# Layer 0's softmax denominators: logarithm, exponential and a Newton step in place of a reciprocal

### What is the reference?

```python
xn = _group_norm(xf, gn_w, gn_b)
qkv = jnp.einsum('oc,bct->bot', qkv_w, xn) + qkv_b[None, :, None]
qkv = qkv.reshape(b * HEADS, 3 * c // HEADS, T)      # 8 images x 8 heads, 32 channels, T = 1024
q, k, v = jnp.split(qkv, 3, axis=1)
weight = jnp.einsum('bct,bcs->bts', q * scale, k * scale)
weight = jax.nn.softmax(weight.astype(jnp.float32), axis=-1)
h = jnp.einsum('bts,bcs->bct', weight, v)            # softmax divides by the sum of the exponentials
h = jnp.einsum('oc,bct->bot', proj_w, h.reshape(b, c, T)) + proj_b[None, :, None]
```

### Which lines change?

ScalarE writes the logarithm of the denominators into a scratch tile (the last two token tiles of `t_tok`, which are free at that time) and then the exponential of its negative. For the units within an image these stand after the exponentials of slots 2 and 3, for the last unit ahead of the copy of its values. VectorE waits for the denominators at slot 2, and at slot 4 makes one Newton step out of two operations, whose sign the product in `outputs` takes back. The bound on the lengths of q and k under which no row maxima are subtracted is lowered from 50 to 30. In the last stage (`routing`) two semaphores are merged, and the first 2 pieces of the result are loaded by the SyncE queue instead of the first 4, the rest by GpSimd's.

```diff
 STEPS = len(SHIFTS)
 PIECES = 2 * B
 P_RING = 8
+FIRST = 2
 
 LOADS = 4
 UNITS = 2 * HG
...
 STORES = 2 * 16
 TILES = ((("k", 0), ("q", 0), ("k", 1), ("q", 1)),
          (("k", 0), ("k", 1), ("q", 0), ("q", 1)))
-SAFE_LENGTH = 50.0 / QK_SCALE
-MAIN_STEPS = 40
+SAFE_LENGTH = 30.0 / QK_SCALE
+MAIN_STEPS = 44
 GN_STEPS = 14
 WO_BANKS = 4, 6, 5, 7
 V_BANKS = 0, 1, 4, 6
...
             pass
         xn_lo = sb("xn_lo", [P, KC, T], F32R)
         t_tok = sb("t_tok", [P, TT, C])
+        guess = t_tok[:, TT - 2:TT, :].rearrange("p t c -> p (t c)")
 
         w0_in, w1_in = (a[:].rearrange("p k n -> p (k n)")[:, 0:KC * 3 * C].rearrange("p (k o) -> p k o", k=KC)
                         for a in (dacc, h_sb))
...
                     q0 = u // HG * HALF
                     act.activation(h_sb[:, u % HG, q0:q0 + HALF], ps[:, 6, :], ACT.Copy).then_inc(pv_copied, 1)
 
+                def guess_log(u):
+
+                    if u == 0:
+                        act.wait_ge(stored, it * STORES + STORES)
+                    act.wait_ge(den_mm, it * UNITS + u + 1)
+                    act.activation(guess, ps[:, 7, :], ACT.Ln).then_inc(guess_ln, 1)
+
+                def guess_inverse(u):
+                    act.wait_ge(guess_ln, it * UNITS + u + 1)
+                    act.activation(guess, guess, ACT.Exp, scale=-1.0).then_inc(guess_inv, 1)
+
                 for n in range(2, NS):
                     exponential(it, n)
-                    if n % SLOTS == 1 and n > SLOTS:
-                        take_values(n // SLOTS - 1)
+                    if n > SLOTS:
+                        u, slot = divmod(n, SLOTS)
+                        if slot == 1:
+                            take_values(u - 1)
+                        if slot == 2:
+                            guess_log(u - 1)
+                        if slot == 3:
+                            guess_inverse(u - 1)
+                guess_log(UNITS - 1)
+                guess_inverse(UNITS - 1)
                 take_values(UNITS - 1)
 
                 def take_tokens(half, banks):
...
 
 
             def invert(it, u):
-                dve.wait_ge(den_mm, it * UNITS + u + 1)
-                main.add(dve.reciprocal(rec[:], ps[:, 7, :]))
+
+                dve.wait_ge(guess_inv, it * UNITS + u + 1)
+                main.add(dve.tensor_tensor(rec[:], ps[:, 7, :], guess, ALU.mult))
+                main.settle(it)
+                main.add(dve.scalar_tensor_tensor(rec[:], rec[:], 2.0, guess, ALU.subtract, ALU.mult))
 
             def outputs(it, u):
                 main.settle(it)
                 q0 = u // HG * HALF
                 h = h_sb[:, u % HG, q0:q0 + HALF]
                 dve.wait_ge(pv_copied, it * UNITS + u + 1)
-                dve.tensor_tensor(h, h, rec[:], ALU.mult).then_inc(h_done, 1)
+                dve.scalar_tensor_tensor(h, h, -1.0, rec[:], ALU.mult, ALU.mult).then_inc(h_done, 1)
 
             def back(it, ahead):
                 main.n = 0
...
 
                 for n in range(NS):
                     u, kt, s = n // SLOTS, n % SLOTS // 2, n % 2
-                    if n % SLOTS == 0 and u:
+                    if n % SLOTS == 2 and u:
+                        dve.wait_ge(den_mm, it * UNITS + u)
+                    if n % SLOTS == 4 and u:
                         invert(it, u - 1)
                     if n % SLOTS == 6 and u:
                         outputs(it, u - 1)
...
             sp.dma_start(cst[:], consts).then_inc(r_in, 16)
             sp.dma_start(gt[:].rearrange("p t e -> p (t e)"), gates).then_inc(r_in, 16)
             sp.dma_start(ew[:], experts.rearrange("e (k p) o -> p e k o", p=P)).then_inc(w_in, 16)
-            sp.wait_ge(rank_ready, 1)
+            sp.wait_ge(ranks_act, 2)
             sp.wait_ge(route_ready, 1)
             sp.dma_start(table, route[:].rearrange("p a n -> p (a n)")).then_inc(table_out, 16)
 
             sp.wait_ge(added, 16 * E)
-            for q in range(P_RING // 2):
+            for q in range(FIRST):
                 sp.dma_start(t_in[:, q], t3_rows[q]).then_inc(first_in[q], 16)
             for q in range(PIECES):
                 b, half = divmod(q, 2)
...
```

More of the change, by code:

```diff
@@ L258, in images @@
         den_mm = sem("den_mm")
+        guess_ln = sem("guess_ln")
+        guess_inv = sem("guess_inv")
         pv_copied = sem("pv_copied")
@@ L1420, in routing @@
         scanned = sem("scanned")
-        shift_ready = sem("shift_ready")
-        rank_ready = sem("rank_ready")
+        ranks_act = sem("ranks_act")
         route_ready = sem("route_ready")
@@ L1434, in routing @@
         added = sem("added")
-        first_in = [sem(f"first_in{i}") for i in range(P_RING // 2)]
+        first_in = [sem(f"first_in{i}") for i in range(FIRST)]
         fin_mm = sem("fin_mm")
@@ L1506, in _ @@
             pool.wait_ge(added, 16 * E)
-            for q in range(P_RING // 2, PIECES):
+            for q in range(FIRST, PIECES):
                 if q >= P_RING:
@@ L1550, in _ @@
             for q in range(PIECES):
-                if q < P_RING // 2:
+                if q < FIRST:
                     pe.wait_ge(first_in[q], 16)
                 else:
-                    pe.wait_ge(rows_or_piece_in[q % P_RING], 16 * ((q - P_RING // 2) // P_RING) + 32)
+                    pe.wait_ge(rows_or_piece_in[q % P_RING], 16 * ((q - FIRST) // P_RING) + 32)
                 for kc in range(KC):
@@ L1572, in _ @@
             act.wait_ge(pick_mm, 2)
-            act.activation(col[:, 1:2], ps[:, 2, 0:1], ACT.Copy).then_inc(shift_ready, 1)
+            act.activation(col[:, 1:2], ps[:, 2, 0:1], ACT.Copy).then_inc(ranks_act, 1)
             act.wait_ge(scanned, 2)
-            act.wait_ge(shift_ready, 1)
-            act.activation(route[:, 0, :], mask[:, 3, :], ACT.Identity, bias=col[:, 1:2]).then_inc(rank_ready, 1)
+            act.wait_ge(ranks_act, 1)
+            act.activation(route[:, 0, :], mask[:, 3, :], ACT.Identity, bias=col[:, 1:2]).then_inc(ranks_act, 1)
             for e in range(E):
@@ L1675, in _ @@
             dve.scalar_tensor_tensor(route[:, 1, :], ps[:, 1, :], 1.0, equal, ALU.add, ALU.mult).then_inc(route_ready, 1)
-            dve.wait_ge(rank_ready, 1)
+            dve.wait_ge(ranks_act, 2)
             dve.tensor_scalar(weighted[:], ident, route[:, 0, SL - 1:SL], None, ALU.mult).then_inc(pick_ready, 1)
```

### What does the profiler show before the change?

The page is one execution under the profiler, slowest core; times in us unless marked ns, Lnnn a source line. Parts: engine busy times, 40 slices in busy tenths (PEclk is TensorE's granted clock), DMA queues, the critical chain, the costliest instruction groups (busy, mean ns, idle before and its releaser), DMA issues. The chain is left out here.

```text
span 1594.1 us, 23838 instructions
## 1 busy us (share of the span) xinstructions
PE 1346.1 (84%) x9154; PEld 768.6 (48%) x9155; DVE 1179.7 (74%) x1959; ACT 945.2 (59%) x1275; POOL 61.8 (4%) x67
## 2 busy tenths in 40 slices
PE   4998999899989999899989998999999999611234
PEld 3435653476337633764366535653476337301223
DVE  4598679966987689867986798679876985567712
ACT  2784768566855687568847684768566855302112
POOL 2000000000000000000000000000000000000341
PEclk9999999999999999999999999999999999755556
DMA  4601470057003620444024601570047003120249
GB/s 131 147 1 38 110 199 1 28 113 180 28 28 80 151 89 1 108 112 128 1 75 102 170 1 34 114 200 1 28 108 181 31 1 80 53 72 0 66 102 365
DMA packets 65572, 137.84 MB, mean 86 GB/s; under 512 B 13088, under 2 KB 35360, under 8 KB 65456
## 3 DMA queue, kind: packets, MB, share of 16 engines
q1 hardware_dynamic: 56912, 108.72, 27.0%
q0 software_dynamic: 8544, 27.56, 5.5%
HBM read 33.97 MB, written 26.77 MB: 38 GB/s over the span
## 5 line engine op out<-in xcount | busy, mean ns | idle before, releaser
L827 ACT ACTIVATE probs<-ps 128x1024 f32<-128x1024 f32 x512 | 492.6, 1035 | 64.2 <-PE ps L521 60.1
L1218 DVE TENSOR_TENSOR dacc<-dacc,probs 128x1024 f32<-128x1024 f32 x320 | 368.7, 1221 | 0.0
L521 PE MATMUL ps<-q_st,k_st 97*128 97x512 f32 x1024 | 314.6, 427 | 16.3 <-issue 9.0
L521 PEld LDWEIGHTS ps<-q_st,k_st 97*128 97x128 f32 x1024 | 171.3, 188 | 238.2 <-ACT probs L827 173.7
L555 PE MATMUL ps<-probs,v_sb 128*32 128x512 f32 x2048 | 273.0, 605 | 0.0
L1187 DVE RECIPROCAL rec<-ps 128x512 f32<-128x512 f32 x32 | 107.4, 3358 | 54.6 <-PE ps L535 54.6
L555 PEld LDWEIGHTS ps<-probs,v_sb 128*32 128x32 f32 x2048 | 44.0, 108 | 101.0 <-issue 82.2
L420 PE MATMUL ps<-xn_hi,w_hi 128*128 128x512 f32 x256 | 83.1, 406 | 8.5 <-DVE xn_lo L1119 8.3
L813 ACT ACTIVATE v_sb<-ps 128x512 f32<-128x512 f32 x64 | 38.1, 595 | 82.0 <-PE ps L428 81.4
L938 ACT ACTIVATE probs<-ps 128x512 f32<-128x512 f32 x128 | 69.1, 594 | 23.5 <-PE ps L720 23.3
L561 PE MATMUL ps<-h_sb,wp_sb 128*128 128x512 f32 x128 | 64.7, 641 | 18.5 <-DVE h_sb L1194 18.5
(11 more groups left out here) (224 smaller groups left out, 2032.7 us busy)
## 6 DMA issues: line engine op xcount, KB each, us to landing
q_st<-hi SPq DMA_DIRECT2D x256, 128.0 KB, 2.4
k_st<-hi SPq DMA_DIRECT2D x128, 128.0 KB, 2.3
q_st<-lo SPq DMA_DIRECT2D x128, 128.0 KB, 2.4
probs<-in_x POOLq DMA_DIRECT2D x8, 1024.0 KB, 5.2
k_st<-lo SPq DMA_DIRECT2D x64, 128.0 KB, 2.3
t_sb<-in_x POOLq DMA_DIRECT2D x8, 1024.0 KB, 5.2
t_rows<-t_tok SPq DMA_DIRECT2D x8, 1024.0 KB, 4.9
ln_rows<-t_sb SPq DMA_DIRECT2D x8, 1024.0 KB, 7.3
```

The source lines that it names most:

```text
L521: mm = pe.matmul(ps[:, 2 * (n % BANKS) + i, :], k_st[0:STACK + 1, h, kt * P:kt * P + P], q_st[0:STACK + 1, h, half * HALF:half * HALF + HA ...
L827: act.activation(probs[:, n % RING, :], two_banks(2 * (n % BANKS)), ACT.Exp, scale=QK_SCALE).then_inc(exp_done, 1)
L1218: ins = dve.tensor_tensor(acc, acc, probs[:, n % RING, :], ALU.add)
```

### What were the times without the change?

| | |
|---|---|
| median of 3 runs | 1594.54 us |
| the profiled execution's own time | 1595.98 us |
| its span in the profile | 1594.1 us |
| TensorE (PE) busy | 1346.1 us, 84% |
| VectorE (DVE) busy | 1179.7 us, 74% |
| ScalarE (ACT) busy | 945.2 us, 59% |
| `rec` by reciprocal, L1187 | 32 times, 3358 ns each, 107.4 us |
| exponentials of layer 0, L827 | 512 times, 1035 ns each, 492.6 us |
| granted TensorE clock over 222 to 301 us (attention of the second image) | 1.00 |
| TensorE, VectorE, ScalarE busy in those 79 us | 78.50, 69.07, 61.55 us |

### What was expected?

Layer 0's attention was taken to run close to TensorE's limit, with VectorE tied to it through the `dacc` sums; 22 us more inside images less 4 us behind last units gave 18 us more, 1613 us, range 1599 to 1622.

### What happened to the run time?

Slower: a run takes 0.83% more time than it did.

The changed kernel takes 1607.45 us (median of 4 runs, 1606.69 to 1610.53) against 1595.32 us before (4 runs): the medians differ by 12 us; the ratio is 1.0083, with a 95% interval of 1.0067 to 1.0098, which is 11 to 16 us more. The engine that was relieved did become less busy.

What follows compares the result with a forecast made beforehand.

Steps and rivals of the forecast that it cites:

- the right side: Whole kernel: slower by over 0.3%, chance 0.84; within 0.3% 0.08, faster by over 0.3% 0.08.
- The reciprocal is hidden: Inside an image: VectorE's 3.36 us reciprocal runs while it would otherwise wait for the new unit's exponentials.
- VectorE is 0.9 us late: Where units meet inside an image: VectorE reaches the rest of the unit about 0.9 us later, TensorE's sums with it.
- also waits a little: Inside an image: TensorE waits a little for exponentials pushed back 1.3 us by the logarithm and its inverse; no cost given.
- 24 x 0.9 = 22 us inside the images: Three places in each image where VectorE and TensorE's sums come 0.9 us later: 22 us more in all.
- 0.5 us gained behind each image's last unit: Behind the last unit, 1.39 us on ScalarE plus 1.4 on VectorE replace an exposed 3.36: 8 times, 4 us less.
- 18 us in all: Whole kernel: 22 us more inside the images and 4 us less behind the last units, 18 us more.
- The other changes count as nothing: Lowered bound should still leave out the row maxima; the last stage's moved loads were counted as nothing.
- The strongest case for the other side: TensorE's slack in the unit absorbs delayed exponentials and VectorE's later end; only the 4 us gain stays, 1590 us.

### Why the prediction came out on the right side, and which terms were mis-sized

The main cause of the 12 us: inside an image the change puts a logarithm and an exponential of ScalarE between exponentials that TensorE is waiting for, and a unit of 18.73 us becomes 19.50. With those two operations alone, nothing reading them and the reciprocal left in place everywhere, a unit takes 19.48 us and the kernel 1611.21 us against 1596.53 beside it. VectorE's part is a second cause, which by itself costs 0.56 of these 0.77 us: with its two steps alone, and no logarithm inside the image, a unit takes 19.28 us; that kernel, which also has the gain behind each image's last unit, took 1602.28 us. Both chains are late, side by side, and the longer one sets the time.

- *The reciprocal is hidden, so taking it away saves nothing inside an image.* This held. Its 3.36 us ran while VectorE waited for the new unit's exponentials; in the changed kernel VectorE stands idle for 3.66 us at that point. Nor would an earlier VectorE have helped: before, TensorE's sums over VectorE's `dacc` already start 0.88 us after the sums ahead of them (110.52 - 109.64), the distance without a wait. VectorE's busy time fell by 59.4 us and the kernel got slower.
- *VectorE is 0.9 us late, from the logarithm's 0.69 us and two steps of 0.7.* Near: 0.8 us by the rows (VectorE's third addition of a unit starts 5.42 us after ScalarE's copy of the values, before 4.62). The logarithm was priced by its length, 0.69 us in layer 1, but the exponential behind it starts 0.48 us after it (111.73 to 112.21), since the rows of ScalarE's operations overlap at their ends. The Trainium skill says of this, in "ScalarE: Activation LUTs", section "What ACT_TABLE_LOAD costs", that back-to-back operations overlap by about 93 ns. The rows agree in kind, with 0.12 us here: 0.60 us long, 0.48 us to the next start.
- *TensorE "also waits a little" for the delayed exponentials.* This is the step that was mis-sized: it had no price and was taken for small beside VectorE's lateness, when it is about as large. The logarithm and the exponential of its negative push ScalarE's next exponentials back by 0.48 and then 1.0 us, not 1.3 (they start 1.88 and 3.31 us after the copy of the values, before 1.40 and 2.30), and ScalarE's two operations by themselves make a unit 0.75 us longer. VectorE's two steps by themselves make it 0.56 us longer, with VectorE 0.60 us late; with the logarithm ahead of them it is 0.80 us late. That the sum, which prices VectorE's chain alone, still came near is in part luck: the two delays happen to be of one size and run side by side, so together they cost 0.77 us. At the end of a unit in the second image, TensorE's sums over VectorE's `dacc` start 0.91 us after the sums ahead of them, where 0.88 is the distance without a wait.
- *24 x 0.9 = 22 us inside the images.* Measured 0.75, 0.77 and 0.83 us at the three places in an image where one unit follows another, 8 times: 18.8 us.
- *0.5 us gained behind each image's last unit, 4 us.* Measured 0.65 us, 8 times: 5.2 us. With the change there alone the kernel took 1588.73 us against 1596.53 beside it, of which the trace shows 4.2 us over 7 of the 8 images' ends; the rest is open. The reciprocal is exposed there, and ScalarE is idle for 2.34 us ahead of its logarithm.
- *18 us in all.* The rows give 18.8 - 5.2 = 13.6, the traces 14.9 from the first `dacc` sums to the last (with 7 of the 8 gains), the timed medians 12.1; what was forecast too high is the lateness of a unit, 0.9 for 0.77, and what was too low is the gain at the end.
- *The other changes count as nothing.* For the lowered bound the traces bear it out: TensorE runs 9154 instructions before and 9155 after, so the row maxima are still left out. For the last stage it is not shown: from the last `dacc` sums of an execution to the end of its span it is 289.3 us before (1594.1 - 1304.8), 288.8 after (1604.9 - 1316.1) and 286.4 to 288.9 in four other kernels with the same last stage. So a gain of up to 3 us can lie there, 0.65 us of which can be the gain behind the eighth image. These changes were not run alone.

The strongest case for the other side was that TensorE has the slack to take all this up, so that only the gain at the end stays, at 1590 us. It failed because there is no slack where two units meet: at the second and third pair of scores each delay of an exponential is passed on (2.65 and 2.34 us between pairs instead of 2.16 and 2.14). With ScalarE's operations put ahead of its copy of the values, into 2.2 us of waiting, and VectorE's two steps ahead of its first addition, most of the cost goes, and the kernel takes 1593.37 us against 1596.53 beside it.

### What carries over to other kernels?

Before work is moved from a busy engine to a less busy one, look at what each does at that moment: here the busy one was hiding 3.36 us in a wait, and the less busy one had just then a queue of nine exponentials without a break. Where an in-order engine gets new work, its place in the queue decides: the same change cost some 0.8 us a unit with ScalarE's operations between the exponentials, 0.1 to 0.35 us with them in the wait ahead of those, and gained 0.65 us where the engine was idle. When two chains meet at one wait, test each alone: here either one alone kept most of the cost of the pair (0.75 or 0.56 us of 0.77), and the sum of both is 1.31.

### What did the runs show of the hardware?

A reciprocal over 128 x 512 from PSUM takes VectorE 3358 ns, a product of the same shape 686 ns, so that the two steps of a Newton inverse take less than half of one reciprocal. Logarithm and exponential alternate on ScalarE without a reload: the trace of the changed kernel has one table load in the whole execution, in its groups by line (count, busy us, mean ns, idle before):

```profile
L794 ACT ACT_TABLE_LOAD x1 | 1.3, 1283 | 0.8 <-PEq L1777 0.8
```

The Trainium skill states in "ScalarE: Activation LUTs", section "Table sets: the hidden batching unit", that one set holds both functions, so that a logarithm and an exponential need one load. The trace agrees, with that single load of 1283 ns.
